# Residual products of a graph attention network spread behind eight pairs of a node tile instead of six

**Profile.** The page is one execution under the profiler, slowest core; times in us unless marked ns, Lnnn a source line. Parts: engine busy times, 40 slices in busy tenths (PEclk is TensorE's granted clock), DMA queues, the critical chain, the costliest instruction groups (busy, mean ns, idle before and its releaser), DMA issues. The chain is left out here.

```text
span 2765.9 us, 56519 instructions
## 1 busy us (share of the span) xinstructions
PE 2191.7 (79%) x16936; PEld 1539.3 (56%) x16937; DVE 1634.1 (59%) x4663; ACT 458.9 (17%) x975; POOL 1349.3 (49%) x1559
## 2 busy tenths in 40 slices
PE   1286888871999999999699288887488788888676
PEld 0285676750666666666366288886255455455344
DVE  6664777775566766775476555555355555554354
ACT  1242111102111121121111211110111111111111
POOL 1520000001877777887476200000588888888585
PEclk9999999985999999999799699998699999999898
DMA  3343444432899989998396444443687887888483
GB/s 113 130 169 123 141 143 142 144 97 91 314 328 341 323 322 331 330 331 317 142 315 213 151 145 144 144 143 113 208 283 270 288 291 267 289 289 270 139 295 116
DMA packets 205615, 604.52 MB, mean 219 GB/s; under 512 B 43611, under 2 KB 50943, under 8 KB 205422
## 3 DMA queue, kind: packets, MB, share of 16 engines
q0 software_dynamic: 113120, 380.96, 39.9%
q1 hardware_dynamic: 92302, 221.68, 24.2%
HBM read 628.84 MB, written 56.14 MB: 248 GB/s over the span
## 5 line engine op out<-in xcount | busy, mean ns | idle before, releaser
L1291 POOL DMA_INDIRECT whi<-xl_d,arena x700 | 770.7, 1101 | 166.8 <-issue 162.2
L1429 DVE TENSOR_TENSOR arena<-arena 128x256 f32<-128x256 bf16 (+1 forms) x1000 | 270.9, 322 | 273.7 <-PE ps L1639 266.1
L1579 PE MATMUL ps<-whi,arena 128*64 128x384 f32 x1600 | 317.4, 524 | 134.0 <-DMA whi<-xl_d,arena 123.9
L1083 POOL MEMSET aux<- 128x416 bf16 x2 | 3.7, 1865 | 839.3 <-POOLq L1108 466.8
L1291 POOL DMA_INDIRECT wlo<-xl_d,arena x310 | 351.3, 1133 | 90.1 <-issue 89.5
L1574 PE MATMUL ps<-whi,arena 128*64 128x256 f32 x2400 | 290.3, 390 | 57.0 <-DMA whi<-xl_d,arena 56.7
L1601 PE MATMUL ps<-whi,wlo 128*128 128x384 f32 (+1 forms) x1100 | 256.3, 374 | 0.0
L1579 PEld LDWEIGHTS ps<-whi,arena 128*64 128x64 f32 x1600 | 106.5, 142 | 260.3 <-issue 192.3
L1574 PEld LDWEIGHTS ps<-whi,arena 128*64 128x64 f32 x2400 | 163.3, 139 | 155.5 <-issue 78.1
L1574 PE MATMUL ps<-wlo,arena 128*64 128x256 f32 x1640 | 212.6, 391 | 18.5 <-DMA wlo<-xl_d,arena 14.8
L1601 PEld LDWEIGHTS ps<-whi,wlo 128*128 128x128 f32 x1100 | 193.1, 194 | 53.5 <-issue 44.4
(11 more groups left out here) (282 smaller groups left out, 3385.1 us busy)
## 6 DMA issues: line engine op xcount, KB each, us to landing
arena<-qrow_d SPq DMA_DIRECT2D x208, 256.0 KB, 3.4
arena<-hT_d SPq DMA_DIRECT2D x50, 384.0 KB, 3.2
arena<-in_x SPq DMA_DIRECT2D x48, 384.0 KB, 3.1
xl_d<-arena SPq DMA_DIRECT2D x50, 256.0 KB, 2.2
arena<-xl_d SPq DMA_DIRECT2D x25, 512.0 KB, 7.0
hT_d<-arena SPq DMA_DIRECT2D x25, 512.0 KB
arena<-hT_d SPq DMA_DIRECT2D x25, 512.0 KB, 3.6
wlo<-hT_d SPq DMA_DIRECT2D x25, 512.0 KB
```

Source lines behind the costliest of these rows:

```text
L1083: pool.memset(parts[:, :, 6 * H:NA], 1.0)
L1291: return pool.indirect_dma_start(out=buf, out_offset=None, in_=xl_d[n][:, :], in_offset=bass.IndirectOffsetOnAxis(ap=ap, axis=0), bounds_c ...
L1429: last = nc.vector.tensor_tensor(wone[:, i % SLOTS, g, :, :], onehot[par][:, g, i, :].unsqueeze(1).to_broadcast([P, H, HALF]), w_w[par][:, ...
L1579: nc.tensor.matmul(rows_of(agg[par][b], g)[:, 0:CUT], weights[:, 0, :], rows[:, b * CUT:(b + 1) * CUT], start=begin, stop=False, skip_grou ...
```

**Timings so far.**

- time, median of 3 runs (lowest to highest): 2764.95 us (2761.32 to 2765.14)
- profiled execution: its own time, its span: 2767.62 us, 2765.9 us
- TensorE, VectorE, ScalarE, GpSimd busy: 79%, 59%, 17%, 49% of the span
- first aggregation, 900 to 1000 us: TensorE, GpSimd busy, granted clock, DMA share: 99.85 us, 79.44 us, 1.00, 0.91
- second aggregation, 2100 to 2200 us: the same: 85.84 us, 83.66 us, 0.98, 0.80
- waits of TensorE for gathers, 700 to 1300 us: 5.7 us in 3 waits
- residual products, mean of a copy out of PSUM, first layer (L1362): 0.543 us

**Computes.**

```python
xl = (x @ W).reshape(n, heads, out_ch)
e = jax.nn.leaky_relu(alpha_src[src] + alpha_dst[dst], 0.2)
...
msg = xl[src] * alpha[:, :, None]
out = jax.ops.segment_sum(msg, dst, num_segments=n)
...
h = gat_conv(x, edge_index, W1, a_src1, a_dst1, b1, HEADS, HID, True)
h = layer_norm(h, g1, be1)
h = jax.nn.relu(h)
h = h + (h0 @ Wr1 + br1)
h1 = h
h = gat_conv(h, edge_index, W2, a_src2, a_dst2, b2, 1, OUT_DIM, False)
h = layer_norm(h, g2, be2)
h = h + (h1 @ Wr2 + br2)
```

**Patch.** The 3K products of a half are numbered through and cut into four parts, behind pairs two to five for the first half and seven to ten for the second. In the first layer the parts have four or five products, in the second six. The order of the products stays, and the wait for the low part stands before the first product that reads it.

```diff
-                    def residual(t, b, q):
-
-                        if q == 0:
+                    terms = [(a, w, k) for a, w in ((hThi, whi), (hThi, wlo), (hTlo, whi)) for k in range(K)]
+
+                    def residual(t, b, m):
+
+                        if m == 0:
                             pe.wait_ge(hi_ready, tiles0 + t + 1)
                             pe.wait_ge(res_ready, slices0 + 2 * t + b + 1)
-                        if q == 2:
-                            pe.wait_ge(lo_ready, tiles0 + t + 1)
-                        a, w = ((hThi, whi), (hThi, wlo), (hTlo, whi))[q]
-                        for k in range(K):
+                        for q in range(m * 3 * K // 4, (m + 1) * 3 * K // 4):
+                            if q == 2 * K:
+                                pe.wait_ge(lo_ready, tiles0 + t + 1)
+                            a, w, k = terms[q]
                             last = nc.tensor.matmul(pR[b][:, 0:CUT], a[:, k * P:(k + 1) * P], weight(w, layer, k, 1)[:, b * CUT:(b + 1) * CUT],
-                                                    start=(q == 0 and k == 0), stop=(q == 2 and k == K - 1))
-                        if q == 2:
+                                                    start=(q == 0), stop=(q == 3 * K - 1))
+                        if m == 3:
                             last.then_inc(res_done, 1)
...
-                            if 2 <= i < 5:
-                                residual(t, 0, i - 2)
-                            if 6 <= i < 9:
+                            if 1 <= i < 5:
+                                residual(t, 0, i - 1)
+                            if 6 <= i < 10:
                                 residual(t, 1, i - 6)
```

**Forecast.** TensorE was taken to bound the first aggregation, GpSimd's gathers the second. From 2765 us, 4 us for further parts less 2 us of waits won back gave 2767 us, range 2760 to 2774 us.

**Effect.** Run time went up by 0.67%.

The time rose to 2778.43 us (median of 7 runs, 2774.36 to 2790.18) against 2764.57 us for the kernel before (7 runs, 2755.49 to 2767.67). The ratio over these runs is 1.0067, 95% interval 1.0051 to 1.0083: about 18 us slower (14 to 23), where 2 were forecast. The medians alone differ by 13.9 us. The profiled execution took 2777.47 us, its span is 2775.7 us; TensorE is busy 2207.2 us against 2191.7, at nearly the same mean granted clock (0.937 and 0.934). The two profiled executions stand only 9.9 us apart, since that of before (2767.62 us) lies at the upper end of its runs.

A forecast was written before the change was run, and what follows sets the result against it.

The forecast's parts named there:

- What bounds each aggregation: First aggregation: TensorE sets the pace, waiting only 5.7 us for gathers; second: gathers issued by GpSimd, TensorE waiting 97.5 us.
- The price of a further part: First layer, on TensorE's path: about 0.10 us beside its products, two parts in 25 tiles, 5 us, perhaps 4.
- What even spacing gives back: First layer: slots come free more evenly, winning 2 us of TensorE's 5.7 us of waits for gathers.
- The second layer and the late end: Second layer counted as nothing; last part ends about 2 us later, ScalarE still finishing half a microsecond before TensorE's need.
- The faster rival: First layer: nearly all gather waits vanish, switch cost below 0.05 us, time 2758 us; faster by over 0.2%: chance 0.16.
- The slower side: Whole kernel: slower by over 0.2%, chance 0.26.

**Why the prediction was wrong.**

**What bounds each aggregation: right.** TensorE sets the pace of the first one, and a node tile there went from 31.33 to 31.77 us, where TensorE did not wait; in the second the gathers that GpSimd issues do, and parts alone cost nothing there (eight parts ending at the old place gave 0.9997 of the time before, interval 0.9983 to 1.0011).

**The price of a further part: the term that failed.** The forecast was that a part costs about 0.10 us beside its products, 4 to 5 us in all; the tiles show 10.6 us. The forecast took only the gap between a pair's closing product and the part, 0.12 us against 0.02, and booked the 1.59 us of the part itself wholly as work of its six products. Parts of four, six and nine products took 1.13, 1.59 and 2.30 us: 0.23 us a product and 0.2 us fixed. With the gap, a part costs about 0.3 us. Of the two new parts one, behind pair two, pays this in full. The other, behind pair ten, stands ahead of the products that close the node tile, before which the weights were switched anyway; it adds only about 0.1 us. So the two cost 0.44 us a tile, and over 24 tiles 10.6 us on the path. This is the main cause of the measured 18 us: with eight parts in the first layer alone the kernel took 1.0057 of the time before, 15.7 us, and with four parts there it took 0.9969, at 30.68 us in the shortest tiles. From the first tile's closing to the last one's, the first aggregation took 785 us with four parts a tile, 797 to 801 with six and 809 to 812 with eight.

The price goes with a stop of the weight loads: 0.21 us idle ahead of each part and 0.36 us behind it, against none between two pairs. The pairs use weights of 64 columns, the residual of 128. The Trainium skill, in TensorEngine Tiling (Array Packing), Key Properties, says that changing the tiling mode drains TensorE. The trace fits that, as the loads of the pairs run on and stop for 0.21 us where the width changes; but behind the part ahead of the closing products, which have the same 128 columns, they stop too, for 0.28 us. The runs show the price of the border; they do not show the drain itself, nor how much of the price is the change of width.

**What even spacing gives back: not shown.** Two microseconds were counted on, out of 5.7 us of waits. TensorE's waits for gathers from 700 to 1300 us were 3.7 us after the change, 2.0 us less. But in three kernels whose first layer is that of before, with the same six parts, they were 1.5, 2.2 and 2.7 us: one execution differs from the next by more than the fall. That the figure came out as counted is chance. More than the 5.7 us could not be won there in any case.

**The second layer and the late end: missed.** The forecast counted nothing for the second layer, because GpSimd's pace stays, and checked the later end only inside the loop of the first layer. There it held: ScalarE's copy of the product, its split of the next input and its copy of the turned tile run one behind the other and still end half a microsecond before TensorE needs them. But the late part is followed by things outside the steady tile. In a node tile with leftover edge tiles ScalarE stages the first of them only after copying and splitting, and TensorE waits 5.06 us instead of 3.65 in the first layer and 5.05 instead of 3.60 in the second; after the last tile of the first layer TensorE waits 2.63 us instead of 0.77 for the turned tile. In the first layer this adds 3 to 4 us to the 10.6. Eight parts in the second layer alone, ending behind pair ten, cost 1.0022 of the time (1.0011 to 1.0033), six parts ending there 1.0011 (1.0001 to 1.0021). With eight parts at the old end it was 0.9997 (0.9983 to 1.0011). So the late end is at fault there, not the number, though the intervals of eight late and eight early parts touch; of its size only the 1.45 us at the leftover tiles is seen on the path. What makes up the rest is open. A candidate is the pace of GpSimd itself, whose small products ahead of the gathers took 70.6 to 76.4 us in the traces with a late end against 65.8 to 70.1 in the others, one execution each. In SBUF — State Buffer, section "SBUF: two separate sides", the Trainium skill says that some VectorE operations and GpSimd's hold a shared port pair against each other for a whole instruction; whether the VectorE work that the late end shifts, the low part of the split, does this here, no run tells.

**The faster rival** needed a price below 0.05 us a part, and falls with it. The slower side had a chance of 0.26 but no price of its own; the fixed time of a part would have given it one.

**What to carry to other kernels.**

Before a block of matmuls is cut finer, take the time of a part from two sizes of it, not from the gap ahead of it: the slope is the work, the rest is paid again at every cut. On an engine that already sets the pace without waiting, finer interleaving has only the remaining waits to win, and fewer, longer parts can be the better direction. When the last piece moves towards the end of an iteration, follow its consumers into the rare paths, the leftovers and the end of the loop, too, not only the steady state.

**What was not expected of the hardware.**

Where the stream goes from 64-column weights to 128-column ones and back, the weight loads stop for 0.21 us on the way in and 0.36 us on the way out, at full granted clock, the same for parts of four and of six products. It cannot be seen as idle time of TensorE's matmuls, which counted as busy for the whole of 200 us in 1100 to 1300 us of the kernel after. And a part is cheaper ahead of products that need a switch anyway: two further parts cost 0.65 us a tile when both stand between pairs, and 0.44 us when one of them comes just before the closing products.
